# The graph stage with the adjacency as moving operand, logits on centred weights in PSUM, and rows normalised after the gather

**Profiler page.** The page is one execution under the profiler, slowest core; times in us unless marked ns, Lnnn a source line. Parts: engine busy times, 40 slices in busy tenths (PEclk is TensorE's granted clock), DMA queues, the critical chain, the costliest instruction groups (busy, mean ns, idle before and its releaser), DMA issues.

```text
span 747.0 us, 24863 instructions
## 1 busy us (share of the span) xinstructions
PE 649.2 (87%) x9170; PEld 605.9 (81%) x9170; DVE 532.5 (71%) x1717; ACT 549.2 (74%) x1011; POOL 481.5 (64%) x430
## 2 busy tenths in 40 slices
PE   3457677776967666999999999999999999999996
PEld 3457677776632446999999999999999999999996
DVE  6197879995677985767767676676767767676774
ACT  3688989996840775777777777777777777777773
POOL 7987777886402005767777676777767677676753
PEclk9878999998995557999999999999999999999999
DMA  7055767777702902222222222222222222222310
GB/s 176 1 169 170 205 191 198 221 217 243 237 10 3 6 0 72 69 67 71 69 70 70 69 69 66 68 67 73 67 67 69 67 71 68 70 71 66 64 32 1
DMA packets 82350, 68.37 MB, mean 92 GB/s; under 512 B 23824, under 2 KB 73126, under 8 KB 82246
## 3 DMA queue, kind: packets, MB, share of 16 engines
q1 hardware_dynamic: 69202, 37.89, 21.8%
q0 software_dynamic: 12400, 28.90, 14.4%
q10 hardware_dynamic: 644, 0.12, 0.1%
HBM read 41.57 MB, written 27.07 MB: 92 GB/s over the span
## 4 chain that ended last, share of the span: by engine, by line
PE 71%; ACT 9%; DVE 7%; DMA 5%; issue 4%; POOL 3%; SPq 1%; POOLq 0%; ACTq 0%; DVEq 0%
PE banks L816 57%; DMA adj_in<-in_adj 4%; PE banks L785 3%; ACT xd L561 3%; PE banks L823 2%; ACT relu L574 2%; ACT pair_rows L587 2%; PE banks L745 2%; PE banks L702 1%; PE banks L694 1%; PE banks L685 1%; ACT aggT L581 1%; PE banks L733 1%; ACT adjT L568 1%; PE banks L676 1%
## 5 line engine op out<-in xcount | busy, mean ns | idle before, releaser
L1129 DVE TENSOR_TENSOR hid_l<-banks,hid_h 128x1024 f16<-128x1024 f32 x155 | 189.9, 1225 | 135.0 <-ACT banks L655 135.0
L816 PE MATMUL banks<-xh,wts 128*128 128x128 f16 x2480 | 234.6, 220 | 3.8 <-DVE xl L1109 3.8
L653 ACT ACTIVATE hid_h<-banks 128x1024 f16<-128x1024 f32 x155 | 158.7, 1024 | 105.7 <-PE banks L816 105.7
L816 PE MATMUL banks<-wts,hid_h 128*128 x2480 | 233.0, 219 | 0.0
L816 PE MATMUL banks<-wts,hid_l 128*128 x1240 | 223.7, 219 | 0.0
L500 POOL DMA_INDIRECT out<-result,list_i x155 | 157.4, 1016 | 100.9 <-DVE result L1120 100.6
L816 PE MATMUL banks<-xl,wts 128*128 128x128 f16 x1240 | 217.1, 220 | 0.0
L492 POOL DMA_INDIRECT tile_row<-token_rows,list_i x155 | 159.8, 1031 | 87.5 <-issue 87.5
L816 PEld LDWEIGHTS banks<-xh,wts 128*128 x2480 | 198.1, 98 | 4.4 <-DVE xl L1109 4.4
L816 PEld LDWEIGHTS banks<-wts,hid_h 128*128 128x128 f16 x2480 | 190.6, 98 | 1.8
L655 ACT ACTIVATE banks<-banks 128x1024 f32<-128x1024 f32 x155 | 156.2, 1008 | 4.9
(11 more groups left out here) (194 smaller groups left out, 966.0 us busy)
## 6 DMA issues: line engine op xcount, KB each, us to landing
token_rows<-pair_rows SPq DMA_DIRECT2D x32, 512.0 KB, 4.0
x_in<-in_x SPq DMA_DIRECT2D x32, 256.0 KB, 3.8
adj_in<-in_adj SPq DMA_DIRECT2D x32, 256.0 KB, 4.2
tile_row<-token_rows,list_i POOLq DMA_INDIRECT x155, 2.9
out<-result,list_i POOLq DMA_INDIRECT x155, 2.3
w_f<-in_w SPq DMA_DIRECT2D x2, 1024.0 KB, 7.7
token_rows<-wab SPq DMA_DIRECT2D x1, 128.0 KB, 22.7
gnn_w_in<-in_gnn_w ACTq DMA_DIRECT2D x1, 64.0 KB, 2.9
```

What stands on the lines that cost most here:

```text
L653: act.activation(hid_h[:, u % 3], z, ACT.Gelu, scale=1.0 / WSCALE).then_inc(hh_ok, 1)
L816: last = pe.matmul(out, stationary, moving, start=start, stop=stop)
L1129: dve.tensor_tensor(hid_l[:, u % 3], z_u, hid_h[:, u % 3], ALU.subtract).then_inc(hl_ok, 1)
```

**Timings so far.**

| | us |
|---|---|
| median of 3 runs (lowest, highest) | 748.41 (747.86 to 751.2) |
| profiled execution, its time | 749.08 |
| profiled execution, its span | 747.0 |
| PE busy | 649.2 (87%) |
| ACT busy | 549.2 (74%) |
| DVE busy | 532.5 (71%) |
| POOL busy | 481.5 (64%) |

**Reference program.**

```python
def reference(x, adj, ...):
    def _L0_gnn_ref(node_features, adj_matrix, W, b):
        degree = jnp.sum(adj_matrix, axis=-1)
        d_inv_sqrt = jnp.power(degree, -0.5)
        d_inv_sqrt = jnp.where(jnp.isinf(d_inv_sqrt), 0.0, d_inv_sqrt)
        norm_adj = adj_matrix * d_inv_sqrt[:, :, None] * d_inv_sqrt[:, None, :]
        transformed = jnp.einsum('bnf,of->bno', node_features, W) + b
        output = jnp.einsum('bnm,bmo->bno', norm_adj, transformed)
        return jax.nn.relu(output)

    def _L0_ffn_ref(x, Wr, br, ln_g, ln_b, W1, b1, W2, b2):
        xt = x.reshape(N, D)
        logits = xt @ Wr + br
        probs = jax.nn.softmax(logits, axis=-1)
        top_p, top_idx = jax.lax.top_k(probs, 2)
        weights = top_p / top_p.sum(axis=-1, keepdims=True)
        mu = xt.mean(axis=-1, keepdims=True)
        var = ((xt - mu) ** 2).mean(axis=-1, keepdims=True)
        xn = (xt - mu) * jax.lax.rsqrt(var + 1e-5)
        xe = xn[None, :, :] * ln_g[:, None, :] + ln_b[:, None, :]
        h = jax.nn.gelu(jnp.einsum('end,edh->enh', xe, W1) + b1[:, None, :], approximate=False)
        y = jnp.einsum('enh,ehd->end', h, W2) + b2[:, None, :]
        ...   # the two chosen experts' y, summed with their weights

    x = x + _L0_gnn_ref(_layernorm(x, axis=-1), adj, W, b)
    x = x + _L0_ffn_ref(_layernorm(x, axis=-1), Wr, br, ln_g, ln_b, W1, b1, W2, b2)
    return x
```

**Change tried.** Both x and the adjacency are laid out by unit, with the four graphs of a partition side by side, and the adjacency is handed over with its last two axes exchanged, so that it is the moving operand as it lies; its transposes and their eviction are gone. The degree is a product with a column of ones in PSUM. The logits are products of the transposed unnormalised row with router weights centred by a matrix; they stay in two PSUM banks until VectorE scales them, and the search for the two best experts is done in two halves. A stored row has the unnormalised x, a scale, a mean and the two shares of the experts (528 bytes after 1,032); VectorE normalises a list's rows after the gather. VectorE takes the residual addition from GpSimd, GpSimd does two powers of 8 columns per unit in place of one of 16, and its constants are made behind the last unit in place of at the fourth. The pipeline has seven steps.

```diff
 AHEAD = 9
...
-    LW = 104
     FAR = 32768.0
...
+        raw = banks[:, 6:8, :].rearrange("p n (c e) -> p (n c) e", e=E)
...
+        STAT1, XD, GNN, STAT2, TURN, LOGITS = 1, 2, 3, 4, 5, 6
...
-        W_LOAD, W_STEP = UNITS - 2, UNITS + 2
+        W_LOAD, W_STEP = UNITS - 1, UNITS + 2
+        W1_BANK, W1_FREED = (0, 1, 2, 3, 0, 1, 2, 3), (0, 0, 0, 0, 1, 2, 3, 4)
...
                     ge(sp, x1_ok, u - RING_A + 1)
                     sp.dma_start(x_in[:, r], pick(x_u, u)).then_inc(x_ld[r], 16)
-                    ge(sp, z_ok, u - RING_A + 1)
-                    ge(sp, adjT_ps, u - RING_A + 1)
+                    ge(sp, agg_ps, u - RING_A + 1)
                     sp.dma_start(adj_in[:, r], pick(adj_u, u)).then_inc(adj_ld[r], 16)
-                if t.active[7]:
-                    u, m, r = t.unit(7)
-                    ge(sp, xn_ok, u + 1)
-                    ge(sp, xn_act_ok, u + 1)
-                    sp.dma_start(pick(rows_u, u)[:, :, 0:2 * D], pair_rows[:, r]).then_inc(rows_st[r], 16)
+                if t.active[TURN]:
+                    u, m, r = t.unit(TURN)
+                    ge(sp, x1_ok, u + 1)
+                    sp.dma_start(pick(rows_u, u)[:, :, 0:D], x1[:, r]).then_inc(rows_st[r], 16)
...
+            sp.wait_ge(scale_ok, UNITS)
             sp.wait_ge(wab_ok, 1)
-            sp.dma_start(rows_c[:, :, 2 * D:2 * D + 2], wab[:, :, :]).then_inc(wab_st, 16)
+            sp.dma_start(rows_c[:, :, D:ROW], scales[:, :, 1:5]).then_inc(wab_st, 16)
...
+                pool.wait_ge(y1_ok, 2)
+                pool.tensor_scalar(b1_hl[0:E, :], b1_in[0:E, :], WSCALE, None, ALU.mult).then_inc(b1_ok, 1)
...
             def step(t):
-                if isinstance(t.i, int) and t.unit(0)[0] == 4:
+                if t.active[STAT1]:
+                    u, m, r = t.unit(STAT1)
+                    ge(pool, z1_ok, u + 1)
+                    ge(pool, xs_ok, u - 1)
+                    pool.tensor_tensor(y1[:, r % 2], z1[:, r % 2], neg_half[:, 0:2 * GPU], ALU.pow).then_inc(y1_ok, 1)
+                if t.active[STAT2]:
+                    u, m, r = t.unit(STAT2)
+                    ge(pool, z2_ok, u + 1)
+                    ge(pool, scale_ok, u - 1)
+                    pool.tensor_tensor(y2[:, r % 2], z2[:, r % 2], neg_half[:, 0:2 * GPU], ALU.pow).then_inc(y2_ok, 1)
+                if isinstance(t.i, int) and t.unit(0)[0] == 2:
+                    high_biases()
+                if isinstance(t.i, int) and t.unit(0)[0] == UNITS:
                     constants()
-                if t.active[4]:
-                    u, m, r = t.unit(4)
-                    ge(pool, relu_ok, u + 1)
-                    ge(pool, rows_st[r], 16 * m)
-                    pool.tensor_tensor(pair_rows[:, r, :, D:2 * D], x_in[:, r], relu[:, r % 2],
-                                       ALU.add).then_inc(x1_ok, 1)
-                if t.active[0] or t.active[STAT2]:
-                    u, m, r = t.unit(0)
-                    cols = slice(0 if t.active[0] else 2 * GPU, 4 * GPU if t.active[STAT2] else 2 * GPU)
-                    ge(pool, z_ok, u + 1)
-                    ge(pool, xs_ok, u - 1, UNITS)
-                    ge(pool, xn_ok, u - STAT2 - 1)
-                    ge(pool, xn_act_ok, u - STAT2 - 1)
-                    ge(pool, ratio_ok, u - STAT2 - 1)
-                    pool.tensor_tensor(y[:, r % 2, cols], z[:, r % 2, cols], neg_half[:, cols],
-                                       ALU.pow).then_inc(y_ok, 1)
...
+                if t.active[TURN]:
+                    u, m, r = t.unit(TURN)
+                    ge(act, x1T_ps, u + 1)
+                    ge(act, lg_ps, u - 1)
+                    act.activation(x1T[:, r % 2], bank[3][:, :], ACT.Copy).then_inc(x1T_ok, 1)
...
-                if t.active[STAT2 + 1]:
-                    u, m, r = t.unit(STAT2 + 1)
-                    par = (r + STAT2) % 2
-                    ge(act, nm2_ok, u + 1)
-                    for c in range(GPU - ACT_XN, GPU):
-                        last = act.activation(pair_rows[:, r, c, 0:D - 1], pair_rows[:, r, c, D:2 * D - 1], ACT.Identity,
-                                              bias=nm2[:, r % 2, c:c + 1],
-                                              scale=y[:, par, 3 * GPU + c:3 * GPU + c + 1])
-                    last.then_inc(xn_act_ok, 1)
-                if t.active[7]:
-                    u, m, r = t.unit(7)
-                    ge(act, xnT_ps, u + 1)
-                    ge(act, lg_ps, u - 1)
-                    act.activation(xnT[:, r % 2], bank[6][:, :], ACT.Copy).then_inc(xnT_ok, 1)
...
+                if t.active[TURN]:
+                    u, m, r = t.unit(TURN)
+                    ge(pe, x1_ok, u + 1)
+                    ge(pe, x1T_ok, u)
+                    for c in range(GPU):
+                        last = pe.transpose(bank[3][:, c * P:(c + 1) * P], x1[:, r, c], ident[:, :])
+                    last.then_inc(x1T_ps, 1)
                 if t.active[0]:
                     u, m, r = t.unit(0)
                     ge(pe, adj_ld[r], 16 * m + 16)
-                    ge(pe, adjT_ok, u - 1)
+                    ge(pe, deg_ok, u - 1)
                     for c in range(GPU):
-                        last = pe.transpose(bank[r % 2][:, c * P:(c + 1) * P], adj_in[:, r, c], ident[:, :])
-                    last.then_inc(adjT_ps, 1)
-                if t.active[3]:
-                    u, m, r = t.unit(3)
-                    ge(pe, prep_ok, 1)
+                        last = pe.matmul(bank[r % 2][:, c:c + 1], adj_in[:, r, c], ones_col[:, :], start=True, stop=True)
+                    last.then_inc(deg_ps, 1)
+                if t.active[LOGITS]:
+                    u, m, r = t.unit(LOGITS)
+                    ge(pe, x1T_ok, u + 1)
+                    for c in range(GPU):
+                        last = pe.matmul(raw[:, bass.ds(GPU * u + c, 1), :].rearrange("p c e -> p (c e)"),
+                                         x1T[:, r % 2, c * P:(c + 1) * P], wr_sb[:, :], start=True, stop=True)
+                    last.then_inc(lg_ps, 1)
+                if t.active[GNN]:
+                    u, m, r = t.unit(GNN)
+                    ge(pe, prep_ok, 2)
                     ge(pe, agg_ok, u + 1)
                     ge(pe, relu_ok, u - 1)
...
+                if t.active[XD]:
+                    u, m, r = t.unit(XD)
                     ge(pe, xd_ok, u + 1)
-                    ge(pe, adjT_ok, u + 1)
                     ge(pe, agg_ok, u)
                     for c in range(GPU):
-                        last = pe.matmul(bank[2][:, c * P:(c + 1) * P], xd[:, r % 2, c],
-                                         adjT[:, r % 3, c * P:(c + 1) * P], start=True, stop=True)
+                        last = pe.matmul(bank[2][:, c * P:(c + 1) * P], xd[:, r % 2, c], adj_in[:, r, c],
+                                         start=True, stop=True)
...
-                if t.active[8]:
-                    u, m, r = t.unit(8)
-                    ge(pe, xnT_ok, u + 1)
-                    ge(pe, lg_ok, u - 1)
-                    for c in range(GPU):
-                        last = pe.matmul(bank[3 + 4 * (r % 2)][:, c * LW:(c + 1) * LW], xnT[:, r % 2, c * P:(c + 1) * P],
-                                         wr_sb[:, :], start=True, stop=True)
-                    last.then_inc(lg_ps, 1)
...
+                if e == 3:
+                    pe.wait_ge(x1T_ok, UNITS)
+                ge(pe, w1l_ok, W1_FREED[e])
+                pe.matmul(bank[W1_BANK[e]], mix[:, e, :], w1_f[:, e, :], start=True, stop=False)
+                pe.matmul(bank[W1_BANK[e]], b1_row[:, e, :], b1_hl[:, :], start=False, stop=True).then_inc(mix_ps, 1)
                 pe.wait_ge(w2h_ok, e + 1)
                 if e < 2:
...
+                if isinstance(t.i, int) and t.unit(0)[0] >= UNITS + 1:
+                    first_half(t.unit(0)[0] - UNITS - 1)
+                if t.active[STAT1]:
+                    u, m, r = t.unit(STAT1)
                     ge(dve, x_ld[r], 16 * m + 16)
                     for c in range(GPU):
                         last = dve.bn_stats(stats1[:, r % 2, c], x_in[:, r, c])
...
-                    ge(dve, adj_ld[r], 16 * m + 16)
-                    dve.tensor_reduce(deg[:, r % 2], adj_in[:, r], AX.X, ALU.add)
-                if norm1:
+                    last.then_inc(stats1_ok, 1)
+                    ge(dve, deg_ps, u + 1)
+                    ge(dve, y1_ok, u - 1)
+                    ge(dve, stats1_ok, u + 1)
+                    dve.tensor_scalar(z1[:, r % 2, GPU:2 * GPU], bank[r % 2][:, 0:GPU], TINY, None, ALU.max)
+                    dve.tensor_copy(deg[:, r % 2], bank[r % 2][:, 0:GPU]).then_inc(deg_ok, 1)
...
+                if t.active[XD]:
+                    u, m, r = t.unit(XD)
+                    ge(dve, y1_ok, u + 1)
...
+                if t.active[STAT2]:
+                    u, m, r = t.unit(STAT2)
+                    ge(dve, relu_ok, u + 1)
+                    ge(dve, rows_st[r], 16 * m)
```

(207 more changed lines are left out.)

172 lines of the change are left out of this document (54 added, 118 removed).

**Forecast.** The prediction took PE to set the graph stage's pace after the change, with PE also busy throughout the expert stage. Gains of 29 + 12 + 15 less 8 and 2 made 46 us, hence 702 us, range 686 to 722.

**Outcome.** Change in run time: +1.6%.

| | before | after |
|---|---|---|
| median, us (lowest, highest; 4 runs each) | 748.13 (741.38, 751.2) | 762.13 (752.14, 764.32) |
| ratio to before, 95% interval | 1 | 1.0159 (1.0109 to 1.0209) |
| span of the profiled execution, us | 747.0 | 760.8 |

The account below looks back on a forecast made before the run.

Parts of the forecast that it names:

- ScalarE loses 1.7 us per unit, VectorE gets no heavier: Graph stage, per unit: ACT sheds about 1.7 of 5.0 us; DVE loses the degree reduction and two normalisations, takes the residual addition.
- TensorE will set the pace at 4.4 us, so 32 units give 29 us: Graph stage: PE, with about 4.1 us of work per unit before, paces units at 4.4 us against about 5.3, gaining about 29.
- Moving GpSimd's constants to the end frees 12 us early and costs 8 late: Graph stage: constants behind unit 31 free about 12 us at the start; the last three units' second norm queues behind them, costing 8.
- Fewer stages and half of the search done early save 15 us at the end: From last adjacency's arrival to onehot, 54 us: two stages fewer per unit and half the top-two work early save about 15.
- The normalisation after the gather costs 2 us at most: Expert stage: DVE gains 155 normalisations of roughly 0.33 us, within its slack; 2 us charged.
- The strongest way to a slower kernel, a wait for the normalisation in each list (756 us): Expert stage: PE waits 0.35 us for DVE's normalisation in each of 155 lists, returning 54 us; any slower outcome had chance 0.04.

**Why the prediction was wrong.**

The kernel was forecast at 702 us and took 762.13, 1.6% slower than before (ratio 1.0159, 1.0109 to 1.0209).

**The main cause** is the order of work that came with the change. The transposes of x1 stand first in TensorE's step and write a single PSUM bank; ScalarE empties that bank (x1T) only behind the ReLU, and the ReLU waits for TensorE's second product of the same step. So TensorE and ScalarE take turns, and ScalarE's saved time cannot be used. When ScalarE evicted x1T before the ReLU, and nothing else was changed, the kernel took 736.71 us, 0.9878 of before (0.9835 to 0.992), and a unit in the middle of the graph stage 4.87 us in place of 5.85.

**That the kernel became slower than before, and not only no faster, came with TensorE's clock.** In the changed kernel the granted clock was 0.79 from 100 to 140 us and moved between 1.2 and 2.4 GHz, while TensorE was busy 37.20 of 40 us; before, it was 0.96 at 30.86 us. With the degree product widened from 1 column to 128 and the ring of waits left as it was, the clock was 1.00, a unit took 5.12 us, about as before the change (5.16), and the kernel 741.03 (0.994 of before, 0.9906 to 0.9974). Taken in this order, of the 0.98 us per unit that opening the ring gives, 0.73 went to the clock (5.85 to 5.12) and 0.25 to the ring at full clock (5.12 to 4.87, where VectorE takes over). The two are not independent: opening the ring with the narrow degree kept also raised the clock, to 0.88 over the same 40 us, and doing both gave 734.26 us, 0.9846 of before (0.9801 to 0.9891), an interval that overlaps the one with the ring alone opened. So of the four combinations of these two edits, the clock of 0.79 came only where the ring and the narrow degree product stood together; why it fell there, and which of them counts for how much, is not settled. Narrowing the router's product from 104 columns to 8 in the kernel before (751.43 us, ratio 0.9993, 0.9937 to 1.0048) did not tell it. The Trainium skill, "TensorE: Matmul & The Clock Gate", section "What's actually happening", says that "the default state is throttled, and activity releases the throttle". The trace agrees on the two levels that the section gives, 0.50 and 1.00 of 2.4 GHz. On activity the busy times here decide nothing: 37.20 of 40 us were recorded at 0.79 and 33.10 at 1.00 with the wide degree, but the second product of a unit lasts 1.92 us at the low level and 1.01 at the high one, and the 40 us hold 252 matmul records at 0.79 and 285 at 1.00.

Point by point:

- *ScalarE loses 1.7 us per unit, VectorE gets no heavier.* Right in kind, too large in size. With units of 5.16 us before and 5.85 after, the busy times of 37.55 and 25.63 of 40 us make about 4.8 and 3.7 us per unit for ScalarE, a loss of 1.1; for VectorE 34.64 and 30.60 make about 4.5 in both (estimates from these rows).
- *TensorE will set the pace at 4.4 us, so 32 units give 29 us.* This is the step that failed. The estimate added up TensorE's busy time and took the rest to overlap. The busy time itself was sized well at full clock (with the wide degree 33.10 of 40 us at 5.12 us per unit is 4.2 us); the overlap did not come. Twenty units in the middle took 117.1 us, 103.3 before: 13.8 us lost where 20 x 0.76, about 15 us, were expected to be gained. Even with the ring open and the clock at 1.00 the unit took 4.87 us, since by the chain of waits VectorE's row of dependent small operations (35.54 of 40 us) then sets the pace. The estimate left out three things: the order in which TensorE and ScalarE hand the bank to each other, the fall of TensorE's clock, and VectorE, whose 4.5 us per unit before already stood above the 4.4.
- *Moving GpSimd's constants to the end frees 12 us early and costs 8 late.* The early time was freed but not gained, the late cost was twice as large. With the constants early again in the changed kernel, the start was 15.3 us longer, the end 16.3 us shorter, and the kernel took 761.77 us. But the 8th unit had its first product evicted by ScalarE (aggT) at 61.3 us, before at 61.4, so something else took the early gain. The ring is part of it: with x1T evicted first the 8th unit comes at 56.2 us. The chain of waits shows two more things, neither tried by a run. The degree product now stands on TensorE behind the router weights' preparation, which waits for a transfer until 10.91 us; so GpSimd's first power starts at 14.37 us, before at 8.20. And four bias operations, done by ScalarE before, stand on GpSimd from 17.89 to 26.65 us, where the forecast allowed "a few". Together these are about 15 us. At the end VectorE waits 9.25 us for the power of a second norm, which GpSimd does only behind the constants. The first power of the kernel before:

```profile
...
8.20 1.67 POOL L458 TENSOR_TENSOR y<-z,neg_half 128x8 f32<-128x8 f32 x1 [0.55 <-DVE z L901]
...
```

- *Fewer stages and half of the search done early save 15 us at the end.* Nearly right: from the last of these evictions to the comparison that makes onehot it is 27.9 us with the constants early, 40.1 before, 12.2 us less. In the changed kernel the constants take it back (44.2).
- *The normalisation after the gather costs 2 us at most.* Right: the expert stage is 461.0 us, 461.2 before, with 339 ns of VectorE more per list and TensorE busy 437.96 of 440 us.
- *The strongest way to a slower kernel, a wait for the normalisation in each list (756 us),* came near the measured time by luck; in the expert stage, from 300 to 740 us, TensorE is busy 437.96 of 440 us, and no such wait is in the trace.

The wait at the end, in the timeline of the changed kernel, with GpSimd's constants beside it:

```profile
...
197.25 4.12 POOL L421 TENSOR_SCALAR_AFFINE_SELECT graph_before<-graph_before 128x3584 f16<-128x3584 f16 x1
197.35 4.02 DVE L914 SCALAR_TENSOR_TENSOR z<-z,mv 128x4 f32<-128x4 f32 x1
...
213.58 0.18 DVE L903 COPY scales<-y 128x8 f32<-128x8 f32 x1 [9.25 <-POOL y L467]
...
```

**What to carry to other kernels.**

In a software pipeline of engines with fixed orders, follow the ring for each single-buffered bank before you add up busy times: who fills it, who empties it, and what stands ahead of the emptying instruction in its engine's order. Work taken off the bounding engine is worth nothing where such a ring is as long as that engine's old pace (here 5.12 us at full clock, 5.16 before); put the eviction that frees a bank first, or give the bank a second buffer (the second was not tried here). When a product is made narrower, look at the granted clock and the weight loads of the stretch, not at the columns saved.

**What the hardware showed that was not expected.**

- A narrow product was no cheaper than a wide one. At full clock the degree product with 1 column and the logits with 8 behind it took 0.79 and 0.90 us of the chain (111.43 to 113.11 us); with the degree product 128 columns wide the two took 0.89 and 0.79. Each is eight records on TensorE, each record has its own load of 128 x 128 weights, and eight loads took 0.97 us in the tail of the changed kernel for the 8 column product and for the 128 column product alike. The Trainium skill, "TensorE: Matmul & The Clock Gate", section "Step-by-step: what each phase is for", says that the load's time scales with the columns of the stationary operand; all of these have 128, so no run here shows that scaling.
- TensorE's granted clock was 0.79 where the record had it busy 37.20 of 40 us, and 1.00 at 33.10 us with the wide degree. The second product of a unit took 1.92 us at the low level and 1.01 at the high one, so a high busy time here is in part the low clock itself.
- While GpSimd ran its 4.12 us select, a VectorE operation on 128 x 4 elements took 4.02 us; the same operation had taken 0.16 us at 191.87. It is not a single case: with x1T evicted first the pair is again 4.12 and 4.02 us, and with the constants early a copy of 128 x 8 elements took 8.38 us (0.17 at 191.11) while GpSimd filled its tables. The cause was not tried.
